# Gathering expert rows six tiles ahead, computing two condition ratios inside a mixture of experts, and four PSUM banks in slot attention

### What is the reference?

```python
x = x + slot_attention(cond0(x, f, f))
x = x + moe0(cond1(x, f, f))          # 8 experts, width 512, sparse routing of 2
x = x + attention1(cond2(x, f, f))
x = x + attention2_and_moe1(cond3(x, f, f))   # moe1: 8 experts, width 896, top 2

def cond(r, k, v):                    # k = v = f, the same in all four
    ek, ekv = exp(min(k, 30)), exp(min(k, 30)) * v
    # forward and backward decayed scans over time of both
    num = nf + nb - ekv + euk * v;  den = df + db - ek + euk    # euk = exp(min(u + k, 30))
    return sigmoid(r) * (num / max(den, 1e-8)) * (0.8 + 0.2 * tf)
```

### What was edited?

Three things are edited.

1. In both mixtures the gathers have `AHEAD` = 6 buffers and the scatters `BEHIND` = 4 (before 3 and 2). Six gathers are issued before the loop, and gather(j+6) follows scatter(j). `h_tok` has no buffer of its own any more; it lies in the second half of `planes`.
2. `condition` 2 and 3 are gone from `build`. Their quotients (times the weight 0.8 + 0.2 tf) are computed in moe 0 and kept in two new buffers `ratio2` and `ratio3` (`LATER` = 2, 3). A ratio has two column blocks, so there are four blocks `q`; the weighting by GpSimd stands behind tiles 8, 13, 18 and the last. `apply_ratio(i)` then takes the sigmoid and multiplies. In moe 0 the preparation (`ek`, `bonus`, `ekv`) stands at the head of the block; the scans and the rest are generators, advanced a step at a time: VectorE's twice behind each `hid` product, GpSimd's around the scatters. The quotient is now formed by `reciprocal` on VectorE.
3. In slot attention's pass 2 the products of the levels go to banks 0, 1, 4 and 5 (`AW_BANKS`) in turn, and the waits follow.

```diff
 def build(nc, a):
+        for i in LATER:
+            env[f"ratio{i}"] = ctx.enter_context(nc.sbuf_tensor(f"ratio{i}", [P, CT * N], F32))
         condition(nc, a, env, 1)
         moe(nc, a, env, 0)
-        condition(nc, a, env, 2)
+        apply_ratio(nc, env, 2)
         attention1(nc, a, env)
         clear_signals(nc, env)
-        condition(nc, a, env, 3)
+        apply_ratio(nc, env, 3)
...
+def apply_ratio(nc, env, i):
+        @block.scalar
+            for n in range(2 * CT):
+                nc.scalar.activation(part(gate, n), part(xT, n), ACT.Sigmoid).then_inc(s("gate"), 1)
+        @block.vector
+            for n in range(2 * CT):
+                dve.wait_ge(s("gate"), n + 1)
+                nc.vector.tensor_tensor(part(hT, n), part(gate, n), part(ratio, n), ALU.mult).then_inc(s("h"), 1)
...
@@ slot attention, products(l) @@
-                    if l >= 2:
-                        pe.wait_ge(s("aw_level"), n - 1)
+                    if l >= 4:
+                        pe.wait_ge(s("aw_level"), n - 3)
+                    elif l >= 2:
+                        pe.wait_ge(s("own"), h + 1)
-                        last = mm(ps[:, l % 2, i * w:(i + 1) * w], writes[:, l * N + tile * P:l * N + (tile + 1) * P],
+                        last = mm(ps[:, AW_BANKS[l % 4], i * w:(i + 1) * w], writes[:, l * N + tile * P:l * N + (tile + 1) * P],
...
@@ moe, SP @@
+            if later:
+                sp.dma_start(fT[:, :], a["fT"]).then_inc(s("f_loaded"), 16)
...
@@ moe, ScalarE, behind the copies to h_tok @@
+            if later:
+                act.wait_ge(s("k_min"), 1)
+                A(ek[:, :], ek[:, :], ACT.Exp).then_inc(s("ek"), 1)
+                for n in range(len(later)):
+                    act.wait_ge(s("uk_min"), CT * (n + 1))
+                    A(bonus[:, n * CT * N:(n + 1) * CT * N], bonus[:, n * CT * N:(n + 1) * CT * N], ACT.Exp).then_inc(s("euk"), 1)
...
@@ moe, GpSimd @@
+            if later:
+                pool.wait_ge(s("f_loaded"), 16)
+                pool.wait_ge(s("ek"), 1)
+                g.tensor_tensor(ekv[:, :], ek[:, :], fT[:, :], ALU.mult).then_inc(s("ekv"), 1)
+            def bonuses():
+                for n in range(len(later)):
+                    for ct in range(CT):
+                        q = n * CT + ct
+                        pool.wait_ge(s("euk"), n + 1)
+                        g.tensor_tensor(own, own, ek[:, c], ALU.subtract).then_inc(s("bonus"), 1)
+                        yield
+                        pool.wait_ge(s("bonus"), q + 1)
+                        if q >= 2:
+                            pool.wait_ge(s("num"), q - 1)
+                        g.tensor_tensor(bonus_v[:, (q % 2) * N:(q % 2 + 1) * N], own, fT[:, c], ALU.mult).then_inc(s("bonus_v"), 1)
+                        yield
+            def weights():
+                for n, i in enumerate(later):
+                    for ct in range(CT):
+                        q = n * CT + ct
+                        ratio = env[f"ratio{i}"][:, ct * N:(ct + 1) * N].rearrange("p (b t) -> p b t", b=B)
+                        pool.wait_ge(s("ratio"), q + 1)
+                        g.tensor_tensor(ratio, ratio, tf[:, 2 * B:3 * B].unsqueeze(2).broadcast_to([P, B, T]), ALU.mult).then_inc(s("weighted"), 1)
...
-            for j in range(3):
+            for j in range(AHEAD):
                 gather(j)
             pool.wait_ge(s("dst_row"), 1)
             for j in range(TILES):
+                if j < 2 * CT:
+                    next(side, None)
                 scatter(j)
-                if j + 3 < TILES:
-                    gather(j + 3)
+                if j + AHEAD < TILES:
+                    gather(j + AHEAD)
+                next(side, None)
+                if j in WEIGH_AT:
+                    next(weigh, None)
...
@@ moe, VectorE, ahead of the routing steps @@
+                v.tensor_scalar(ek[:, :], fT[:, :], 30.0, None, ALU.min).then_inc(s("k_min"), 1)
+                for n, i in enumerate(later):
+                    for ct in range(CT):
+                        u = vec[:, V_U + 2 * i + ct:V_U + 2 * i + ct + 1]
+                        v.tensor_scalar(bonus[:, (n * CT + ct) * N:(n * CT + ct + 1) * N], fT[:, ct * N:(ct + 1) * N], u, 30.0,
+                                        ALU.add, ALU.min).then_inc(s("uk_min"), 1)
+            def ratios():
+                part = lambda m, first=0, cols=N: sc[:, m * N + first:m * N + first + cols]
+                def scan(m, src, b, d):
+                    k = src[:, b * T:(b + 1) * T]
+                    v.tensor_tensor_scan(part(m, b * T, T), d, k, 0.0, ALU.mult, ALU.add)
+                    back = part(m + 1, b * T, T)
+                    v.tensor_tensor_scan(back[:, ::-1], d, k[:, ::-1], 0.0, ALU.mult, ALU.add).then_inc(s("scans"), 1)
+                for n, i in enumerate(later):
+                    for ct in range(CT):
+                        q = n * CT + ct
+                        c = slice(ct * N, (ct + 1) * N)
+                        decay = lambda b: dec[:, b * 8 + 2 * i + ct:b * 8 + 2 * i + ct + 1].broadcast_to([P, T])
+                        dve.wait_ge(s("ek"), 1)
+                        for b in range(B):
+                            scan(0, ek[:, c], b, decay(b))
+                            if b % 2:
+                                yield
+                        dve.wait_ge(s("scans"), 2 * B * q + B)
+                        v.tensor_tensor(part(0), part(0), part(1), ALU.add).then_inc(s("den_both"), 1)
+                        dve.wait_ge(s("den_both"), q + 1)
+                        dve.wait_ge(s("bonus"), q + 1)
+                        v.tensor_tensor(part(0), part(0), bonus[:, q * N:(q + 1) * N], ALU.add).then_inc(s("den_sum"), 1)
+                        yield
+                        dve.wait_ge(s("den_sum"), q + 1)
+                        v.tensor_scalar(part(0), part(0), 1e-8, None, ALU.max).then_inc(s("den"), 1)
+                        dve.wait_ge(s("ekv"), 1)
+                        scan(2, ekv[:, c], 0, decay(0))
+                        yield
+                        for b in range(1, B):
+                            scan(2, ekv[:, c], b, decay(b))
+                            if b == 2:
+                                yield
+                        for half in range(2):
+                            if half:
+                                yield
+                            dve.wait_ge(s("den"), q + 1)
+                            v.reciprocal(part(1, half * HN, HN), part(0, half * HN, HN)).then_inc(s("inverse"), 1)
+                        yield
+                        dve.wait_ge(s("scans"), 2 * B * (q + 1))
+                        v.tensor_tensor(part(2), part(2), part(3), ALU.add).then_inc(s("num_both"), 1)
+                        dve.wait_ge(s("num_both"), q + 1)
+                        dve.wait_ge(s("bonus_v"), q + 1)
+                        v.tensor_tensor(part(2), part(2), bonus_v[:, (q % 2) * N:(q % 2 + 1) * N], ALU.add).then_inc(s("num"), 1)
+                        yield
+                        dve.wait_ge(s("num"), q + 1)
+                        dve.wait_ge(s("inverse"), 2 * (q + 1))
+                        v.tensor_tensor(env[f"ratio{i}"][:, c], part(2), part(1), ALU.mult).then_inc(s("ratio"), 1)
+                        dve.wait_ge(s("ratio"), q + 1)
...
```

More of the change, by code:

```diff
@@ L132, in shared @@
         signals=[],
-        gathered=[ctx.enter_context(nc.semaphore(f"gathered{i}")) for i in range(3)],
-        scattered=[ctx.enter_context(nc.semaphore(f"scattered{i}")) for i in range(2)],
+        gathered=[ctx.enter_context(nc.semaphore(f"gathered{i}")) for i in range(AHEAD)],
+        scattered=[ctx.enter_context(nc.semaphore(f"scattered{i}")) for i in range(BEHIND)],
     )
@@ L1038, in _ @@
                 sp.dma_start(w[:, c + UP:c + W], own[:, UP:W]).then_inc(s(f"down_weights{j % 3}"), 16)
-            for slot in range(2):
-                sp.wait_ge(scattered[slot], scattered_by(TILES - 2 + (TILES + slot) % 2))
+            for j in range(TILES - BEHIND, TILES):
+                sp.wait_ge(scattered[j % BEHIND], scattered_by(j))
             for half in range(2):
@@ L1252, in _ @@
+            side = ratios() if later else iter(())
             dve.wait_ge(s("logits_ps"), 1)
@@ L1332, in _ @@
                                     ALU.mult).then_inc(s("hidden"), 1)
+                    next(side, None)
+                    next(side, None)
+            for _ in side:
+                pass
             for half in range(2):
@@ L1346, in _ @@
                 dve.wait_ge(s("final"), 4)
+                dve.wait_ge(s("weighted"), len(later) * CT)
             else:
```

60 lines of the change are left out of this document (44 added, 16 removed).

### What did one profiled run look like?

The page is one execution under the profiler, slowest core; times in us unless marked ns, Lnnn a source line. Parts: engine busy times, 40 slices in busy tenths (PEclk is TensorE's granted clock), DMA queues, the critical chain, the costliest instruction groups (busy, mean ns, idle before and its releaser), DMA issues. The chain is left out here.

```text
span 2965.4 us, 33448 instructions
## 1 busy us (share of the span) xinstructions
PE 2226.3 (75%) x12378; PEld 1729.2 (58%) x12378; DVE 1663.5 (56%) x1815; ACT 1107.3 (37%) x1668; POOL 888.7 (30%) x603
## 2 busy tenths in 40 slices
PE   0788888988889898889882476615734999878786
PEld 0476676666667666776671366613612666577775
DVE  7377667687676776767765500066955766320001
ACT  2445455455455454554532111122922544311110
POOL 3335454344553454544452111120010000001110
PEclk9889888888888898888986587857966999978887
DMA  1000000000000000000000244410001000055554
GB/s 55 33 17 11 10 19 17 19 18 11 10 17 19 18 11 10 18 17 18 2 3 14 87 161 163 173 48 18 1 14 41 11 18 8 3 213 204 204 209 165
DMA packets 38528, 156.65 MB, mean 53 GB/s; under 512 B 6752, under 2 KB 17376, under 8 KB 31728
## 3 DMA queue, kind: packets, MB, share of 16 engines
q1 hardware_dynamic: 33968, 142.50, 13.4%
q0 software_dynamic: 4416, 12.06, 1.2%
HBM read 145.30 MB, written 9.24 MB: 52 GB/s over the span
## 5 line engine op out<-in xcount | busy, mean ns | idle before, releaser
L764 POOL TENSOR_TENSOR sm<-score,pre 128x512 f32<-128x512 f32 x128 | 198.3, 1554 | 536.2 <-ACT score L719 414.3
L1331 DVE TENSOR_TENSOR hid_moe<-silu_moe,ps 128x384 f32<-128x384 f32 (+1 forms) x69 | 44.4, 644 | 509.6 <-PE ps L1122 509.6
L578 PE MATMUL ps<-sm,writes 128*128 128x64 f32 (+1 forms) x1920 | 285.7, 324 | 34.6 <-DVE aw L883 34.6
L578 PEld LDWEIGHTS ps<-sm,writes 128*128 128x128 f32 x1920 | 281.3, 238 | 46.6 <-issue 46.6
L779 DVE SCALAR_TENSOR_TENSOR y<-raw,small,y 128x1024 f32<-128x1024 f32 x192 | 288.8, 1505 | 34.5 <-ACT y L639 30.0
L423 PE MATMUL ps<-hT,wt 128*128 128x512 f32 x512 | 239.4, 611 | 29.3 <-ACT y L639 22.7
L1122 PEld LDWEIGHTS ps<-xt_moe,w_moe 128*128 128x128 f32 x2024 | 248.3, 202 | 7.3 <-ACT xt_moe L1177 3.2
L829 DVE TENSOR_TENSOR pairs<-kq,const 128x512 f32<-128x512 f32 x112 | 168.2, 1502 | 147.2 <-ACT kq L688 147.2
L1122 PE MATMUL ps<-xt_moe,w_moe 128*128 128x128 f32 x2024 | 247.1, 284 | 1.9 <-ACT xt_moe L1177 1.9
L509 PE MATMUL ps<-pairs,wt_t 128*128 128x64 f32 x1792 | 231.2, 286 | 17.8 <-DVE score L844 16.0
L509 PEld LDWEIGHTS ps<-pairs,wt_t 128*128 128x128 f32 x1792 | 225.4, 204 | 22.8 <-issue 22.8
(11 more groups left out here) (294 smaller groups left out, 4125.2 us busy)
## 6 DMA issues: line engine op xcount, KB each, us to landing
w_moe<-in_moe SPq DMA_DIRECT2D x23, 1792.0 KB, 7.6
w_moe<-in_moe SPq DMA_DIRECT2D x23, 1024.0 KB, 5.2
w_moe<-in_moe SPq DMA_DIRECT2D x23, 896.0 KB, 10.1
w_moe<-in_moe SPq DMA_DIRECT2D x23, 512.0 KB, 6.3
wt<-in_gsa SPq DMA_DIRECT2D x16, 640.0 KB, 3.9
beta<-beta_all SPq DMA_DIRECT2D x16, 512.0 KB, 3.4
fT_c<-in_fT SPq DMA_DIRECT2D x4, 1024.0 KB, 4.9
planes_moe<-y_rows SPq DMA_DIRECT2D x8, 512.0 KB, 5.7
```

Source lines behind the costliest of these rows:

```text
L578: last = mm(ps[:, l % 2, i * w:(i + 1) * w], writes[:, l * N + tile * P:l * N + (tile + 1) * P], sm[:, (l % 2) * HN + i * w:(l % 2) * HN + ...
L764: g.tensor_tensor(packed(sm[:, (l % 2) * HN:(l % 2 + 1) * HN], l), halves(score[:, :], l)[1], packed(pre[:, l * HN:(l + 1) * HN], l), ALU. ...
```

### What were the times without the change?

| | |
|---|---|
| median of 3 runs | 2966.43 us (2958.97 to 2969.68) |
| profiled execution, its own time | 2967.25 us |
| its span in the trace | 2965.4 us |
| PE busy | 2226.3 us (75%) |
| DVE busy | 1663.5 us (56%) |
| ACT busy | 1107.3 us (37%) |
| POOL busy | 888.7 us (30%) |
| granted clock of PE, mean | 0.845 |

### What was expected?

It took TensorE's gather stalls in both mixtures, idle conditions and slot attention's bank waits as the bounds: 2967.25 us less 92 (second mixture), 116 (conditions), 55 (first mixture) and 44 (slot attention) makes 2660, range 2600 to 2725.

### What happened to the run time?

Run time went down by 11.6%.

The changed kernel takes 2621.9 us (median of 4, 2621.3 to 2623.0), the kernel before 2968.1 in the same session: ratio 0.884, 95% interval 0.882 to 0.886, 346 us less. The forecast was 2660, from 2600 to 2725. The profiled execution took 2621.3 us, its span is 2619.2, and the mean granted clock rose from 0.845 to 0.905.

The account below looks back on a forecast made before the run.

Parts of the forecast that it names:

- the prediction's own case: Whole kernel: the four stage gains as summed, 2660 us, range 2635 to 2690, chance 45%.
- Second mixture, -92 predicted: Second mixture: gathers six ahead remove TensorE's stalls, 96 us less 4 for late weights; from -99 to -60.
- Rival C: Second mixture: weight loads don't pipeline, a tile takes 11.1 us instead of 9.8; +29, 2689 us, chance 13%.
- Conditions, -116 predicted: Conditions 2 and 3: blocks shrink from 63.7 to 5.0 us, less an Exp table load; -118 to -113.
- First mixture, -55 predicted: First mixture: stalls go, VectorE's side work bounds 16 tiles, loop 237.5 to 177 us, less the head; -25 to -95.
- the head's +6: First mixture's head: preparation and GpSimd's `ekv` delay VectorE's routing steps; 6 us more, 2 to 8.
- Exclusion of VectorE and GpSimd: First mixture's loop: VectorE's two-input instructions wait for GpSimd's 12 long ones; +17 us, 0 to 28.
- Late descriptors, +5: First mixture's loop: GpSimd's gather and scatter issues late or holding up VectorE beside two-input instructions; +5 us, 0 to 26.
- Slot attention, -44 predicted: Slot attention pass 2: four banks remove TensorE's bank waits, 2.9 us in each of 15 heads; -15 to -72.
- rival A: Slot attention: the half-clock stretch goes with its gap; 71 us in place of 44, 2633 us, chance 18%.
- B: First mixture: cheap reciprocal or better overlap leaves TensorE the bound, loop 138 us not 177; 2621 us, chance 12%.
- E: First mixture: VectorE and GpSimd exclusion becomes the rule, up to 361 us lost, 3021 us, slower than before; chance 2%.

Follow-up runs that it names:

- e1: Changed kernel with only the longer gather and scatter queues kept (conditions and pass 2 as before): 2757.1 us against 2963.8 for the kernel before.
- e9: Changed kernel with four bonus buffers and VectorE's 33 side steps spread behind 22 hid products, not 16: 2606.6 us.
- e10: e9 with `ekv` and four bonus instructions behind the first gathers, the others singly behind the gathers of tiles 2, 4, 6 and 9: 2600.7 us.
- e5: Changed kernel with four bonus buffers, so that GpSimd waits for no `num`: 2615.7 us.
- e6: Changed kernel with four bonus buffers, GpSimd's `ekv` and all eight bonus instructions right behind the first six gathers: 2612.6 us.
- e7: e6 with VectorE's first four side steps moved into the head, before the first hid product: 2616.6 us.
- e3: Kernel before with only the ratios moved into the first mixture, four bonus buffers, old queue lengths and two banks: 2850.9 us, ratio 0.9625.
- e8: Changed kernel with VectorE's two products for the next head behind pass 2's last copy: 2581.8 us, ratio 0.871.
- e11: e10 and e8 together: 2565.0 us, ratio 0.864 to the kernel before.

### Why was the prediction right, point by point?

The measured 2621.9 us lie in the range that was given, 2600 to 2725, but 38 us under the forecast of 2660 and under the range of the prediction's own case, 2635 to 2690. The mechanisms held in the main in every stage; the sizes were too careful, most of all in the first mixture. (The ends of the single terms add up to 2583 and 2754, not to 2575 and 2754; nothing else rests on that.)

**Second mixture, -92 predicted, -101.9 measured.** The mechanism was right in every step, and e1 shows it alone. The 4 us for late weights were not needed (there is no wait for `w_moe` in the second mixture). The rest is the tile, 9.60 us by the earlier trace rows, where 209.2/22 makes 9.51, and the tiles outside the stretch from which the 14.58 us a tile came: from first to last hid product the loop lost 101.6 us. Rival C (loads that don't pipeline, 11.1 us a tile) is refuted: a tile takes 9.51 us, and 318 GB/s go through steadily.

**Conditions, -116 predicted, -118.1 and -3.2 measured.** The block was put at 5.0 us and takes 4.93 and 4.95. The sum took 63.7 us for a condition where the earlier trace rows has 63.97, half a microsecond in all. The extra table load of attention 1 cost nothing: it stands at 1869.74 (1.28 us), where ScalarE then waits 11.23 us for VectorE anyway, and that stage became 1.5 us shorter.

**First mixture, -55 predicted, -73.5 measured.** The bound was named rightly: VectorE for 16 tiles. e9 and e10 show that it was the bound: spreading the same work gave back 13.6 us of the loop, and 4.1 more with GpSimd's part in small pieces. The size was off by 18.5 us, all in the loop (177 predicted, 158.2 from the first up product to the end); the head's +6 came as 5.9. The terms that were mis-sized are those of VectorE's list: with its collisions, the scatters' and the stall it was to take 140 us and took 121.4 (1662.1 to 1783.5). The parts, which add up to 16 of the 19 us:
- The reciprocal, the one operation without a row, was taken from the slope between 4 and 8 elements, 4.2 us. It takes 3.33: 7 us too much in eight.
- The scans were counted at their listed 0.67 us. Back to back they start 0.58 us apart: 64 x 0.085 = 5.4 us too much. The other instructions overlap their neighbours in the same way, by less than 0.1 us each, which is as far as the rest can be placed.
- Exclusion of VectorE and GpSimd was put at 17 us. Measured: the 64 scans take 58.2 us where 0.67 each makes 42.9, and the ratio products 8.6 where 4.9 is due, together 19.
- The wait in GpSimd's order for `num` was named with its place (gather 10) and priced at 3 us; VectorE's idle time behind it is 2.0 (see e5).
- Late descriptors, +5: here three of the scatters' issues in the kernel after. The first ran beside a two-input addition, a maximum with one input and the begin of a scan, the second beside three scans, the third beside nothing. VectorE's rows beside the first follow.

```profile
1669.30 2.06 POOL L1295 DMA_INDIRECT y_rows<-y_moe,dst_row_moe  x1 [16.12 <-ACT y_moe L1230]
...
1677.48 1.23 POOL L1295 DMA_INDIRECT y_rows<-y_moe,dst_row_moe  x1 [0.17 <-issue]
...
1785.19 0.99 POOL L1295 DMA_INDIRECT y_rows<-y_moe,dst_row_moe  x1 [3.86 <-ACT y_moe L1230]
...
1669.25 1.23 DVE L1371 TENSOR_TENSOR sc_moe<-sc_moe,bonus_moe 128x1024 f32<-128x1024 f32 x1
1670.51 0.69 DVE L1374 TENSOR_SCALAR sc_moe<-sc_moe 128x1024 f32<-128x1024 f32 x1
```

The issues do stretch, which the prediction had named as a sign of being wrong, but with six tiles of lead TensorE waits for no gather except the one behind the stall: 0 in place of 5. The Trainium skill (SBUF — State Buffer, "Who interferes with whom") says, as an inference, that two-input instructions leave the writing of descriptors alone. For the time this comes out right; for the issues it doesn't, 1.23 us beside scans alone against 0.99 (some issues beside such instructions did not stretch). Its other half, that a two-input instruction and a GpSimd instruction that reads SBUF exclude each other for the whole instruction, is what e6 shows scan by scan. The prediction told the same section's rule for one input without its exception, the faster modes that take both ports: in e7 a maximum with one input, 0.69 us otherwise, took 2.71 us in GpSimd's row of products (L1374, at 1669.46).

**Slot attention, -44 predicted, -49.5 measured.** 2.67 us for each of 15 heads (1346.6 to 1306.6) against 2.9 predicted, so the banks gave 40 us of the 44. The rest lies outside these heads: 7.0 us ahead of the first head's last copy, where e1 and e3, with pass 2 as before, already read 3 us less, and 2.5 us behind the last head's. That the stage passed -44 is no merit of the mechanism. That the wait would move, and that VectorE's list would set the end, is shown by e8. What the prediction kept apart from its own case, the clock (rival A), did half come: the granted clock rose from 0.89 to 0.93 over the 15 heads and TensorE's matmuls took 61 us less, while it stood idle 21 us more. The 71 us of rival A did not come, because a faster TensorE only waits longer for VectorE. The Trainium skill (TensorE: Matmul & The Clock Gate, "HAM oscillation — how this bites in real kernels") has gaps send the clock to its half. Here the low stretch in pass 2 did shrink when two gaps became one (13.00 us at 0.50 from 843 before, 6.8 us at 0.51 from 823.5 after), but TensorE's idle time grew, and the one gap is longer (4.4 us after 2.3). So what in the order of the gaps raised the clock is not shown.

**The rivals.** B (the first mixture bound by TensorE, 2621) has the measured time, but not its mechanism: VectorE is busy 98% for the side list's length. That the total lands on it is chance: four terms were too careful, by 18.5 (first mixture), 9.9 (second), 5.5 (slot attention) and 5.2 us (conditions and attentions), all in one direction. E was never near: 19 us of collisions where it needed over 300.

### What carries over to other kernels?

A serial loop that stands waiting for its gathers hid the side work for free here, and the same side work had a price once the gathers were fetched ahead: add the parts of a change up only after asking which one's stall was another's cover. When an engine becomes the bound by side work, spread that work evenly over all the tiles before making it cheaper: here the even spread, with GpSimd's part in small pieces, gave 18 us of the loop (144.7 to 127.0), a seven times cheaper reciprocal 8. And when a wait is removed from one engine, read the new list of the engine behind it for what can go after the point that others wait for; two products moved in VectorE's list were worth 36 us in 15 heads.

### What did the runs show of the hardware that was not expected?

- A reciprocal of 128x512 float32 on VectorE takes 3.33 us, 6.5 ns an element, against 0.47 us for a copy of the same size; the slope from 4 to 8 elements (8 ns) was a fair upper bound.
- Scans of 256 columns listed at 0.66 to 0.67 us start 0.58 us apart when they stand back to back; sums over many short instructions should go by the pitch.
- Against a row of GpSimd products without gaps, VectorE's two-input instructions get in one at a time: 2.77 us each in place of 0.66. With the eight bonus instructions in one row (e6) the second hid product comes 14.9 us behind the first, with single ones 5.3 (kernel after).
- TensorE's busy time over the same 6676 matmuls differed by 68 us between kernels (1187 to 1119) at granted clocks of 0.89 to 0.94. From the changed kernel to e11 it fell by only 6.6 us (1126.0 to 1119.3) and the 15 heads by 36: there the length went by VectorE's list.
